# The last update: ScalarE copies the turned rows ahead of the two roots of its step

### What does this kernel compute?

```python
for l in range(3):
    m = message_passing(hidden, ...)                      # segment_sum over edges
    hidden = relu(layer_norm(hidden + m, ln_g[l], ln_b[l]))
adjustment = relu(hidden @ W1.T + b1) @ W2.T + b2
x = x + (layernorm(x) + adjustment)
# experts: z = layernorm(x); logits = z @ Wr + br; xn = layernorm(z); top-2 of 8 experts on xn
```

### What does the change do?

In ScalarE's step of `uf_phase`, the copy of tile k-10 is issued ahead of the two roots of tile k-7 instead of behind them. Both keep their waits, their operands and what they signal; nothing else in the program differs.

```diff
                             ins = act.activation(rT[:, n % G, c, :], bank[3 + n % 3][:, c * P:(c + 1) * P], ACT.Relu, bias=bf1[:, c:c + 1])
                         ins.then_inc(S.f_r_ready, 1)
-                    if 7 <= k < NT + 7:
-                        n = k - 7
-                        act.wait_ge(S.f_mean, n + 1)
-                        act.activation(sd2[:, n % G, 0:1], mv[:, 1, n % G, 1:2], ACT.Sqrt, bias=epsc[:, 0:1])
-                        act.activation(sd2[:, n % G, 1:2], mv[:, 1, n % G, 1:2], ACT.Sqrt, bias=epsc[:, 1:2],
-                                       scale=1.0 + EPS).then_inc(S.f_root, 1)
                     if k >= 10:
                         n = k - 10
                         act.wait_ge(S.f_zT_done, n + 1)
                         if n >= G:
                             act.wait_ge(S.f_lg_done, n - G + 1)
                         act.activation(zT_s[:, n % G, :, :], bank[6][:, 0:D].rearrange("p (c n) -> p c n", n=P),
                                        ACT.Copy).then_inc(S.f_zT_ready, 1)
+                    if 7 <= k < NT + 7:
+                        n = k - 7
+                        act.wait_ge(S.f_mean, n + 1)
+                        act.activation(sd2[:, n % G, 0:1], mv[:, 1, n % G, 1:2], ACT.Sqrt, bias=epsc[:, 0:1])
+                        act.activation(sd2[:, n % G, 1:2], mv[:, 1, n % G, 1:2], ACT.Sqrt, bias=epsc[:, 1:2],
+                                       scale=1.0 + EPS).then_inc(S.f_root, 1)
```

### Where does the old version spend its time?

The page is one execution under the profiler, slowest core; times in us unless marked ns, Lnnn a source line. Parts: engine busy times, 40 slices in busy tenths (PEclk is TensorE's granted clock), DMA queues, the critical chain, the costliest instruction groups (busy, mean ns, idle before and its releaser), DMA issues.

```text
span 3695.4 us, 87831 instructions
## 1 busy us (share of the span) xinstructions
PE 3426.3 (93%) x25408; PEld 2968.6 (80%) x25409; DVE 2460.5 (67%) x6794; ACT 2701.4 (73%) x8426; POOL 2458.8 (67%) x2552
## 2 busy tenths in 40 slices
PE   6888879999999998999999999899999998769998
PEld 2444659999999867999999986899999997659998
DVE  7888447777777765777777775677777778631111
ACT  4999678888888757888888866788888884324443
POOL 3777137777777775777777775777777776524443
PEclk9999979999999999999999999999999999979999
DMA  2000267777777636777777743777777775346664
GB/s 80 1 1 1 96 211 207 206 208 207 205 207 207 185 104 203 207 206 207 207 207 207 208 140 131 211 207 207 207 208 206 208 208 184 117 149 186 182 177 120
DMA packets 264903, 630.75 MB, mean 171 GB/s; under 512 B 56095, under 2 KB 128726, under 8 KB 256471
## 3 DMA queue, kind: packets, MB, share of 16 engines
q0 software_dynamic: 161376, 477.59, 46.6%
q1 hardware_dynamic: 103431, 152.05, 12.2%
HBM read 577.72 MB, written 52.04 MB: 170 GB/s over the span
## 4 chain that ended last, share of the span: by engine, by line
PE 43%; POOL 20%; issue 19%; DMA 10%; DVE 4%; ACT 2%; POOLq 0%; SPq 0%; DVEq 0%; ACTq 0%
POOL arena L573 14%; DMA arena<-kv_d,gidx 9%; PE bank L1570 9%; POOL rec_d L557 7%; PE bank L1560 7%; PE bank L1761 5%; PE bank L1773 5%; PE bank L1545 5%; PE bank L1529 4%; PE bank L1523 2%; PE bank L1605 2%; PE bank L1553 2%; PE bank L1611 1%; PE bank L1683 1%; PE bank L1664 1%
## 5 line engine op out<-in xcount | busy, mean ns | idle before, releaser
L573 POOL DMA_INDIRECT arena<-kv_d,gidx x1764 | 1763.1, 1000 | 728.1 <-issue 535.5
L1570 PE MATMUL bank<-att,arena 128*128 128x128 f32 x7056 | 945.9, 277 | 24.4 <-DVE att L857 22.1
L1560 PEld LDWEIGHTS bank<-qbd,kt_s 128*128 128x128 f32 x7056 | 932.1, 193 | 33.9
L1560 PE MATMUL bank<-qbd,kt_s 128*128 128x128 f32 x7056 | 934.9, 276 | 0.0
L1570 PEld LDWEIGHTS bank<-att,arena 128*128 128x128 f32 x7056 | 861.0, 193 | 44.1 <-DVE att L857 41.2
L828 DVE TENSOR_REDUCE sc<-bank 128x32 f32<-128x512 f32 x882 | 608.2, 690 | 311.1 <-PE bank L1560 298.4
L1306 ACT ACTIVATE kt_s<-bank 128x512 f32<-128x512 f32 x882 | 526.7, 597 | 251.5 <-PE bank L1545 239.6
L1545 PE MATMUL bank<-ident,arena 128*128 128x128 f32 x3528 | 619.1, 282 | 62.8 <-DMA arena<-kv_d,gidx 50.6
L857 DVE TENSOR_TENSOR att<-at_s,oh 128x512 f32<-128x512 f32 x882 | 609.3, 691 | 25.9
L1545 PEld LDWEIGHTS bank<-ident,arena 128*128 128x128 f32 x3528 | 408.2, 142 | 160.3 <-DMA arena<-kv_d,gidx 123.4
L875 DVE TENSOR_TENSOR arena<-stage,arena 128x64 f32 x1764 | 399.0, 226 | 195.9 <-DVE arena L875 112.4
(11 more groups left out here) (246 smaller groups left out, 4000.6 us busy)
## 6 DMA issues: line engine op xcount, KB each, us to landing
arena<-in_pack SPq DMA_DIRECT2D x56, 1030.0 KB, 5.1
arena<-kv_d,gidx POOLq DMA_INDIRECT x1764, 3.7
oh<-oh_d SPq DMA_DIRECT2D x222, 64.0 KB
kv_d<-arena SPq DMA_DIRECT2D x50, 256.0 KB, 2.0
xin<-hid_d SPq DMA_DIRECT2D x75, 128.0 KB, 2.1
arena<-in_w SPq DMA_DIRECT2D x8, 1024.0 KB, 8.1
kv_d<-arena SPq DMA_DIRECT2D x5, 1280.0 KB, 5.1
hid_d<-arena SPq DMA_DIRECT2D x50, 128.0 KB, 2.0
```

The lines of the kernel that those rows point to most:

```text
L573: pool.indirect_dma_start(kv[:, t // UB, t % UB, :], None, kv_d, bass.IndirectOffsetOnAxis(gidx[:, h, t - h * HT:t - h * HT + 1], 0),).the ...
L1560: ins = mm(bk[:, o:o + P], kt_s[:, p % 2, u, c, :], qbd[:, p % 4, u, :], start=False, stop=(c == KC - 1), skip_group_check=True)
L1570: ins = mm(bank[5 + p % 3][:, o:o + P], kv[:, b, u, D + g * DH:D + (g + 2) * DH], att[:, b % 2, u, :, g:g + 2, :].rearrange("p s g h -> p ...
```

### What were the times without the change?

| what | value |
|---|---|
| median of 3 runs | 3695.44 us (3686.41 to 3697.9) |
| profiled execution: time, span | 3697.17 us, 3695.4 us |
| granted TensorE clock, mean | 0.974 of full speed |
| busy share of the span: PE, DVE, ACT, POOL | 93%, 67%, 73%, 67% |
| 3130 to 3210 us of the span (80 us): PE, DVE, ACT, POOL busy | 62.91, 60.31, 29.70, 47.12 us |
| 3210 to 3232 us (22 us): PE, DVE, ACT, POOL busy | 16.35, 11.49, 10.29, 11.37 us |

### What did the forecast say?

The prediction took a ring of waits through ScalarE's copy to bound the steady steps. 13 us there plus 1.5 to 2 us at the pipeline's end made about 14.5 us: 3681 us, range 3673 to 3690.

### What happened to the run time?

Change in run time: -0.56%.

The kernel took 3671.78 us (median of 4 runs, 3669.36 to 3676.14) against 3693.26 us for the kernel before (4 runs, 3686.41 to 3697.9). The ratio is 0.9944, interval 0.9932 to 0.9955: 17 to 25 us less. The profiled execution after took 3676.14 us (span 3674.3 us, mean granted clock 0.974, as before). Busy time did not change: VectorE 2458.4 us, ScalarE 2698.7 us, GpSimd 2459.9 us, TensorE 3426.8 us over the span, each within 3 us of before. The time came out of waits.

A forecast was written before the change was run, and what follows sets the result against it.

The forecast's parts named there:

- The ring of waits: Steady part of the last update: TensorE's update, VectorE's variance, ScalarE's roots, the copy, then TensorE's transposes set the pace.
- the removed wait: TensorE's idle time before transposes needing the bank, 1.11 us in a step, 14.4 us over 13 steps, should vanish.
- The steady steps: Last update: 13 to 14 steps, each shorter by about 0.95 us, give 13 us.
- The allowance for collisions: Steady steps: 0.1 to 0.2 us per step taken off because three engines then run almost without a gap.
- The next limit: Steady steps: VectorE and GpSimd bind next, each with 1.2 us or more per step to give.
- The end of the pipeline: Last steps: the copy no longer starts behind two roots of some 0.4 us; five steps give 1.5 to 2 us.
- The way to no gain: Steady steps: VectorE and GpSimd slow each other by 1.2 us per step, leaving 3693.5 us; chance within 0.3%: 0.31.

### Why was the prediction right in its direction and too small in its size?

**What caused the gain.** In the kernel before, ScalarE took its step in written order: two square roots that waited for VectorE's variance, then the copy that frees the bank. The variance came only after TensorE's update had ended, so TensorE found the bank occupied at the start of each next step: it idled 14.4 us there in 65 us, and 0.0 us after the change. Fourteen steps fell from about 5.17 to 3.93 us, 17.2 us together, and the end of the pipeline by 3.8 us, 21.0 us in all; the medians differ by 21.5 us. Two other ways of taking the wait away show that it was this wait: with the old order on ScalarE and TensorE's transposes moved later in their step, the kernel took 3672.4 us; with the roots still ahead of the copy but on a variance made one step earlier, 3674.2 us. In both, the 13 full steps took 51.13 and 51.12 us, as with the change (51.12), against 67.17 before.

The Trainium skill, PSUM — Partial Sum Buffer, section Engine vs sequencer instructions, says that the queues of ScalarE, VectorE and GpSimd are strictly first in, first out. This trace agrees: the transposes that the copy at 3171.47 us reads had ended at about 3167.2 us, and it ran only behind the roots.

**The ring of waits, and the removed wait: right.** The forecast named update, variance, roots, copy, transposes as the ring, and put the idle time that the profile ascribed to VectorE's L1038 down to the copy as well. All 14.4 us went with the change.

**The steady steps: this is the term that was mis-sized.** The forecast counted the idle time of 1.1 us per step, less 0.1 to 0.2 us for collisions between the engines, and came to 13 us. Measured were 14 steps at 1.23 us, 17.2 us. Both parts were off. The allowance for collisions was a guess without a row behind it, and nothing slowed: over 13 steps VectorE was busy 50.24 us before and 49.88 after, GpSimd 39.67 and 39.49. And the idle time of 1.11 us understated the wait. Start to start, TensorE's transposes came 1.54 us behind those just ahead of them (L1611) before and 0.28 us behind them after, 1.26 us less. L1611 lasts 0.44 us in the profile, so transposes that need not wait start 0.16 us before its modelled end, and the idle time does not count that.

**The next limit: right for VectorE, with TensorE close behind it.** The forecast took VectorE and GpSimd, with 1.2 us or more per step to give, as the next to bind. After the change VectorE had no gap in ten of the 13 steps, 3.96 us each. With VectorE's bias addition (up to 0.95 us) left out of the changed kernel, the step was 3.87 us, all of it TensorE's work: TensorE itself had only 1.3 us per step to give. The forecast had put its step at 4.1 us.

**The end of the pipeline: half.** The forecast had 1.5 to 2 us from the roots' run time in five steps; measured were 3.76 us. Four steps gave 0.37 us each, 1.5 us, as forecast. Another 1.3 us is the last wait of the steady kind, at the first transposes of this stretch. The last microsecond is in the last tiles, for the most part where the copy stood behind roots whose variance was late. The timeline of before shows it:

```profile
3224.91 0.29 ACT L1396 ACTIVATE sd<-mv,epsc 128x1 f32<-128x1 f32 x1 [1.49 <-DVE mv L1026]
3225.11 0.28 ACT L1397 ACTIVATE sd<-mv,epsc 128x1 f32<-128x1 f32 x1
...
3225.29 0.36 ACT L1404 ACTIVATE arena<-bank 128x256 f32<-128x256 f32 x1
```

The transposes that this copy reads had started at 3224.07 us and ended at 3224.49; the transposes behind it started at 3225.80, 1.73 us after the ones before, where after the change the distance is 0.98 us.

**The way to no gain** (VectorE and GpSimd slowing each other by 1.2 us per step) did not happen: their busy time stayed the same. **The range** of 3673 to 3690 us missed the 3671.78 us by 1.2 us. The miss itself is small beside the noise: the forecast started from 3695.44 us, the median of three runs of the kernel before, and a fourth run brought that to 3693.26. The gain does not hang on this: it was 21.5 us where 14.5 were forecast, because both terms above erred to the same side.

### What carries over to other kernels?

On an engine that works in order, look for an instruction that waits long for a late result and stands ahead of one whose input is already there and whose output frees a buffer: moving it behind cost nothing here, and the gain is the wait of whoever needs the buffer. Size it by start-to-start distances of the waiting instructions, up to the slack of the next engine (here the trace of before already had them: the product behind the transposes starts 0.25 us after them without a wait, at 3167.05 and 3166.80 us, and the waiting transposes 1.54 us after the ones ahead, so about 1.29 us were to be had where 1.26 were found), and count slowing between engines only if rows of this kernel show busy time that grows when they overlap more. Taking the wait away by a second route (a later request, an earlier input) tells whether the wait or the order paid.

### What did the runs show of the hardware that was not expected?

- In the profiled execution of before, the first step with the wait ran at a mean granted clock of 0.75; from 3135 to 3137 us it was 0.50, the lower of the two levels, 1.2 GHz. Four products of L1652 took 1.92 us, later 1.03. TensorE had idled 1.18 us just before. With the order of before in that stretch again, the same step had its wait too and the clock was 1.00 (5.14 us); and the 13 steps that follow kept 1.00 in both, though each holds 1.1 us of idle time. What made the difference was not found; it is worth 1.7 us in one trace.
- VectorE's bias addition (L1007), with both inputs in SBUF, took 0.94 us while GpSimd's additions (L605) ran, and 0.42 us once they had ended. Its mean over the 13 steps was 823 ns before the change and 822 ns after, so it took nothing from the gain. The Trainium skill, SBUF — State Buffer, section Who interferes with whom, says that a VectorE instruction with two SBUF inputs contends with a GpSimd instruction that reads SBUF. The trace agrees beside L605: 0.94 against 0.42 us. Beside GpSimd's L632, which reads SBUF too, this addition did not slow: at the end of the pipeline of before four of them ran inside an L632 and took 0.41 to 0.42 us (that L632 took 1.63 to 1.69 us three times and 1.22 us once).
- The time before the stage differs from run to run by more than half the gain: its first L940 came between 3090.19 and 3102.10 us in the six traces. The 13 full steps, where the order was the same, repeated to a hundredth: 67.17 us twice.
